# Who scales the gathered tiles 8 to 22, and how wide they are gathered

## The edit

Tiles 20 to 22 become narrow, so nine wide tiles are left. Of tiles 8 to 22, VectorE scales the even ones and GpSimd the odd ones. 24 gathers are issued ahead of the first scatter. The buffer of scaled tiles keeps 20 places, and both engines now wait for a place.

```diff
-    EARLY = 20
-    UNSCATTERED = 27
+    EARLY = 23
+    ALTERNATE = 8
+    UNSCATTERED = 24
+    SCALED = 20
...
-        scaled = sb("scaled", [P, EARLY, D])
+        scaled = sb("scaled", [P, SCALED, D])
...
+        def by_dve(t):
+
+            return t >= EARLY or t >= ALTERNATE and t % 2 == 0
+
+        def wait_scaled(eng, t):
+
+            late = [by_dve(n) for n in range(t + 1)].count(True)
+            if by_dve(t):
+                eng.wait_ge(scaled_late, late)
+            else:
+                eng.wait_ge(scaled_ready, t + 1 - late)
...
                 pool.wait_ge(gather_in[t % AHEAD], 16 * (t // AHEAD + 1))
-                g.tensor_scalar(scaled[:, t, :], rows[:, t, 0:D], rows[:, t, AT_C:AT_C + 1], None, ALU.mult).then_inc(scaled_ready, 1)
+                wait_for(pool, turn_done, t - SCALED + 1)
+                g.tensor_scalar(scaled[:, t % SCALED, :], rows[:, t, 0:D], rows[:, t, AT_C:AT_C + 1], None, ALU.mult).then_inc(scaled_ready, 1)
...
                 gather(t)
-                if SCALE_LAG <= t < EARLY + SCALE_LAG:
+                if t >= SCALE_LAG and not by_dve(t - SCALE_LAG):
                     scale(t - SCALE_LAG)
...
             def turn_rows(t):
-                if t < EARLY:
-                    pe.wait_ge(scaled_ready, t + 1)
-                else:
-                    pe.wait_ge(scaled_late, t - EARLY + 1)
+                wait_scaled(pe, t)
                 wait_for(pe, rowsT_ready, t)
-                t_.transpose(bank[ZT][:, 0:P], scaled[:, t % EARLY, :], ident[:, :]).then_inc(turn_done, 1)
+                t_.transpose(bank[ZT][:, 0:P], scaled[:, t % SCALED, :], ident[:, :]).then_inc(turn_done, 1)
...
+                if 0 <= s + LOOK + 2 < NT and by_dve(s + LOOK + 2):
+                    scale(s + LOOK + 2)
                 if EARLY <= s + LOOK + 2 < NT:
-                    scale(s + LOOK + 2)
                     add_base(s + LOOK + 2)
```

More of the change, by code:

```diff
@@ L1034, in scale @@
                 dve.wait_ge(gather_in[t % AHEAD], 16 * (t // AHEAD + 1))
-                dve.wait_ge(turn_done, t - EARLY + 1)
-                v_.tensor_scalar(scaled[:, t % EARLY, :], rows[:, t, 0:D], rows[:, t, AT_C:AT_C + 1], None, ALU.mult).then_inc(scaled_late, 1)
+                wait_for(dve, turn_done, t - SCALED + 1)
+                v_.tensor_scalar(scaled[:, t % SCALED, :], rows[:, t, 0:D], rows[:, t, AT_C:AT_C + 1], None, ALU.mult).then_inc(scaled_late, 1)
             def add_base(t):
```

## What the kernel has to compute

```python
x = L0_attn_x                         # 16 x 256 x 128
xn = _layernorm(x)
# attention: q, k = elu(xn @ W.T) + 1
kv = jnp.einsum('bnhd,bnhm->bhdm', k, v)
out = numerator / (denominator + EPS)
out = out.reshape(b, n, d) @ Wo.T
# experts, the tokens sorted by assign = argmax(xn @ centroids.T)
h = _layernorm(xs, ln_g[e], ln_b[e])
h = jax.nn.relu(h @ w1[e].T + b1[e])
ye = xs + h @ w2[e].T + b2[e]
out_sorted = alpha * y + (1.0 - alpha) * xs
# result: x + attention + experts
```

## The kernel as it stood

| what | us |
|---|---|
| median of 3 runs | 161.94 (160.39 to 163.58) |
| the profiled execution | 162.0 |
| its span | 160.2 |
| TensorE matmuls busy | 142.8 |
| GpSimd busy | 119.2 |
| VectorE busy | 108.8 |
| ScalarE busy | 101.9 |

### Its profile

The page is one execution under the profiler, slowest core; times in us unless marked ns, Lnnn a source line. Parts: engine busy times, 40 slices in busy tenths (PEclk is TensorE's granted clock), DMA queues, the critical chain, the costliest instruction groups (busy, mean ns, idle before and its releaser), DMA issues.

```text
span 160.2 us, 4739 instructions
## 1 busy us (share of the span) xinstructions
PE 142.8 (89%) x1138; PEld 135.2 (84%) x1138; DVE 108.8 (68%) x390; ACT 101.9 (64%) x334; POOL 119.2 (74%) x148
## 2 busy tenths in 40 slices
PE   3987999999999999999998269969899999999970
PEld 3976998989887989999998269958899999999960
DVE  3999988996899979876563042545577766565431
ACT  7547889997386778586663233554667666566630
POOL 7647977899569868879886767878877887545553
PEclk9999999999999999999999965999999999999997
DMA  4999100899922899996899455766888788721001
GB/s 151 326 327 416 37 2 0 288 331 264 211 43 60 261 308 330 316 309 171 226 272 325 133 151 140 131 166 143 172 171 177 158 193 170 181 67 39 33 33 33
DMA packets 26601, 29.10 MB, mean 182 GB/s; under 512 B 3024, under 2 KB 20432, under 8 KB 26448
## 3 DMA queue, kind: packets, MB, share of 16 engines
q1 hardware_dynamic: 21808, 23.69, 47.1%
q0 software_dynamic: 4480, 5.05, 18.8%
q10 hardware_dynamic: 288, 0.07, 0.2%
HBM read 18.18 MB, written 10.62 MB: 180 GB/s over the span
## 4 chain that ended last, share of the span: by engine, by line
PE 61%; DVE 11%; ACT 9%; issue 6%; POOL 5%; another core or an unknown queue 2%; DMA 2%; ACTq 1%; SPq 0%; DVEq 0%
PE bank L749 23%; PE bank L761 21%; POOL feat_k L446 4%; PE bank L731 4%; DVE stats L814 4%; PE bank L710 3%; PE bank L741 2%; PE bank L629 2%; ACT k_exp L541 2%; ACT hT L574 2%; PE bank L696 2%; PE bank L720 2%; DMA x<-in_x 2%; DVE xn L862 2%
## 5 line engine op out<-in xcount | busy, mean ns | idle before, releaser
L574 ACT ACTIVATE hT<-bank,b 128x128 f32<-128x128 f32 x156 | 44.8, 370 | 29.8 <-PE bank L749 21.0
L761 PE MATMUL bank<-w,hT 128*128 x312 | 43.6, 284 | 6.0 <-ACT hT L574 5.4
L761 PEld LDWEIGHTS bank<-w,hT 128*128 128x128 f32 x312 | 38.7, 195 | 7.8 <-issue 7.1
L749 PE MATMUL bank<-zT,feat_k 128*128 128x128 f32 x312 | 42.9, 282 | 0.0
L749 PEld LDWEIGHTS bank<-zT,feat_k 128*128 128x128 f32 x312 | 39.6, 199 | 0.0
L409 POOL DMA_INDIRECT out<-rows,token_at x20 | 31.5, 1576 | 7.9 <-DVE rows L1086 4.6
L396 POOL DMA_INDIRECT rows<-z_rows,token_at x20 | 20.3, 1016 | 4.8 <-issue 3.5
L1076 DVE TENSOR_TENSOR weight<-own,rows 128x1 f32<-128x1 f32 x39 | 6.2, 158 | 22.1 <-PE bank L761 15.2
L1071 DVE TENSOR_SCALAR zT<-xn,ln_g,ln_b 128x128 f32 x39 | 13.7, 353 | 9.6 <-issue 8.1
L1086 DVE SCALAR_TENSOR_TENSOR rows<-y_own,weight,rows 128x128 f32 x39 | 13.8, 355 | 7.9 <-DVE y_own L1078 4.3
L417 POOL DMA_INDIRECT out<-rows,token_at x12 | 11.6, 965 | 10.3 <-DVE rows L1086 10.0
(11 more groups left out here) (125 smaller groups left out, 256.3 us busy)
## 6 DMA issues: line engine op xcount, KB each, us to landing
feat_k<-in_w1T SPq DMA_DIRECT2D x39, 256.0 KB
z_rows<-xn SPq DMA_DIRECT2D x4, 528.0 KB, 5.2
z_base_rows<-xn SPq DMA_DIRECT2D x8, 264.0 KB
x<-in_x SPq DMA_DIRECT2D x8, 256.0 KB, 4.9
w<-in_w2T SPq DMA_DIRECT2D x1, 2048.0 KB, 9.8
z_base_rows<-x SPq DMA_DIRECT2D x16, 128.0 KB
out<-x SPq DMA_DIRECT2D x8, 256.0 KB
b<-in_b SPq DMA_DIRECT2D x1, 512.0 KB, 5.4
```

The costliest lines, as they stand in the source:

```text
L574: last = a.activation(hT[:, par, c * P:(c + 1) * P], bank[hidden_bank(s)][:, c * P:(c + 1) * P], ACT.Relu, bias=b1[:, c, bass.ds(e, 1)])
L749: last = t_.matmul(bank[hidden_bank(s)][:, c * P:(c + 1) * P], w1_now[:, s % W1_RING * FC + c, :], zT[:, s % ZT_RING, :], start=True, stop ...
L761: last = t_.matmul(bank[y_bank(s)][:, 0:D], hT[:, par, c * P:(c + 1) * P], w2[:, bass.ds(e * (FC * D) + c * D, D)], start=(c == 0), stop=( ...
```

## A guess before measuring

TensorE's expert steps were taken to bound the kernel, with a DMA-queueing stall from 88 us. Fewer bytes (1.2 us) and less low clock (0.5 us) made 161.9 less 1.7, so 160.2 us, range 156.5 to 163.3.

## Measured

Run time went up by 2.1%.

The changed kernel takes 166.6 us (median of 10 runs, 163.55 to 168.37), the kernel before 162.9 us (10 runs, 160.39 to 163.91). The ratio is 1.0213, with a 95% interval from 1.0119 to 1.0308: slower, clear of the noise, by about 2%; whether it is over or under 2% the interval leaves open. The profiled execution took 166.56 us, its span is 164.8 us. Busy times hardly move: TensorE 143.4 us for 142.8, GpSimd 117.6 for 119.2, VectorE 109.9 for 108.8. The loss lies in waits.

A forecast was written before the change was run, and what follows sets the result against it.

The forecast's parts named there:

- slower the least likely: Whole kernel: chance 0.09 of ending slower, against 0.63 for within 2% and 0.28 for faster by over 2%.
- The cause given to the stall of the kernel before: TensorE, 88 to 95 us: stands because of queueing at DMA engines 91 to 98% busy from 80 to 88 us.
- the term of 1.2 us for fewer bytes: By 88 us: three narrow gathers and one wide replace five wide, 0.34 MB for 0.67, taking 1.2 us off the path.
- 0.5 us for the clock: Behind TensorE's stall, to 100 us: perhaps 0.5 us less at the low granted clock.
- GpSimd relieved ahead of the first scatter: Five scales and three gathers fewer: ready near 82.5 us instead of 90.87, waits for step 7; 3 us gained off path.
- VectorE's eight scales of 0.3 us fit its idle time: VectorE: the eight scales, 0.3 us each, fit into its idle time.
- The way it could end slower: After the first scatter: eight gather-scatter pairs, not five, each 3.2 us; steps stay 0.7 us longer: about 165.5 us; slower 0.09.
- The end: Kernel's end: stays the last step plus the 0.96 us scatter.

## Afterwards

### Why the prediction was wrong

The forecast was 160.2 us, range 156.5 to 163.3, with slower the least likely; it measured 166.6 us.

**The main cause.** With VectorE scaling every other tile, GpSimd issues its gathers in twos 1.31 us apart instead of one every 1.85 us or so, and indirect DMAs that start that close hold back TensorE's semaphore signals. These signals tell VectorE and ScalarE that a matmul is done. Both then wait for matmuls that, by the trace, are done, TensorE waits for them, and its clock falls behind the longest early stall (0.57 from 84 to 88 us). When GpSimd was given a useless operation of a scale's size for each of the seven even tiles 8 to 20, ahead of the first scatter, and nothing else was changed, the kernel took 158.7 us instead of 166.6. With the scales themselves back on GpSimd it took 159.3 us, beside 162.7 for the kernel before. So the alternation costs some 7 us by the medians, about 5 by the ratios (1.0213 for the changed kernel, 0.9897 for this one); the rest of the change, which leaves no gather unspaced ahead of the first scatter, is not shown to gain (ratio 0.9897, interval 0.9717 to 1.0077), and costs little at most.

Over nine profiled kernels, from 60 us on, of the TensorE signals whose matmul ended during an indirect DMA that had started under 1.45 us after the one before it, 164 of 188 were more than 0.2 us late; of the others, 69 of 624. The stretch before the first scatter, 60 to 84.5 us, has 0 late of 31 in the kernel before, 19 of 31 in the changed one, 0 of 27 with the pace put back. (These are the signals whose update could be matched; some records are missing.) That the close DMAs cost the time is shown by these runs; that they do it by holding the signals is read from the trace.

Set against the kernel before, the early loss is only moved: in the two profiles step 33 ended at 147.7 and at 148.3 us, and all but 0.6 of the 4.6 us between them came in the last five steps, of which more below.

**The cause given to the stall of the kernel before** was the step that failed. The prediction took the stall from 88 to 95 us (TensorE was busy 2.4 us of the first six) for queueing behind DMA engines 91 to 98% busy. It was the last five of the 27 gathers, which had no scale between them: they and the scatter behind them start 1.25 to 1.8 us apart. With these spaced by throwaway operations and all transfers kept, TensorE worked through 84 to 92 us beside DMA engines 95% busy, and step 16 ended 9.1 us earlier. (That kernel as a whole took 161.3 us, no less than the kernel before: it lost the time again at the end, as told below.) From this error followed the term of 1.2 us for fewer bytes and 0.5 us for the clock, in place of which the kernel got 3.7 us slower by the medians; and what counted in the change, that it makes more gathers follow each other closely, was booked as relief.

**GpSimd relieved ahead of the first scatter.** It was to be ready near 82.5 us and then wait for step 7. It was ready at 84.3 and waited 8.2 us. (Its own terms, five scales of 0.87 us and three gathers of 1.25, give 82.8 and not 82.5.) That it would wait was right, and that this gains nothing; that freeing it costs nothing was wrong. Step 0 already ended 1.1 us later than before, and step 4 took 4.8 us for 1.9.

**VectorE's eight scales of 0.3 us fit its idle time.** This held: with them kept and GpSimd's pace restored the kernel took 158.7 us, as fast as with the scales back on GpSimd (159.3). Five of them are new work for VectorE (17 scales where it did 12).

**The way it could end slower** was eight pairs of gather and scatter, each 3.2 us, with longer steps beside them, for 165.5 us. The time is near, the reason is not: with the eight pairs and the scales on GpSimd the kernel took 159.3 us. Within a pair the scatter follows the gather by 1.3 us, and steps beside the pairs did take 3.1 us at times. But steps 7 to 16 together took 21.9 us with the eight pairs and the scales on GpSimd, and 30.4 us in the kernel before with its five pairs and its unspaced gathers.

**The end.** It was to stay the last step plus 0.96 us. But three more of the scatters are added ones, which take 1.55 us where a whole one takes 0.96, and three more gathers stand among the scatters. GpSimd was behind and issued whole scatters 1.26 to 1.29 us apart to catch up: the last five steps took 13.5 us instead of 9.4. With only these scatters spaced they took 9.4 us again, though GpSimd then ended last and the time was 165.7 us. Other kernels have this in store too. With the early stall of the kernel before removed, its lead at step 33 shrank from 6.5 to 1.3 us in one step of 7.2 us, beside whole scatters started 1.26 us apart; no run spaced those, so that they are the cause there too is argued, not shown. The changed kernel with GpSimd's pace restored lost time in a step of 6.0 us there, and kept its early lead all the same.

What stays open is what in the chip holds the signals. The Trainium skill, "DMA: Bandwidth & Descriptors", section "SWDGE vs HWDGE vs iDMA", says that GpSimd writes the descriptors of its DMAs into rings that lie in SBUF and that the DMA engines drain. Contention there would be a guess; no run here shows it. Nor did a run part the distance between two DMAs from the length of the operation between them; a memset of 0.12 us between the DMAs left their distance at 1.31 us and the signals late, which shows only that an operation as such is not enough. The useless operations ahead of the first scatter also waited for a gather to land, though only one of seven waited long (0.89 us); those between the whole scatters had no such wait. And added scatters 1.85 us apart mostly left TensorE alone (7 of 144 signals late), so a limit lies somewhere between 1.3 and 1.85 us here, if it is one.

### What to carry to other kernels

Before work is taken off an engine that also issues DMAs, ask how closely its DMAs will then follow one another, and look at waits of the other engines that end "remote", or long after the matmul they wait for. A busy DMA share beside a stall is no proof: see whether the stall is there when the same bytes move at another pace, and whether it is also there where the share is 15%. A lead won in the middle is only kept if the engine that ends the kernel can follow at a pace that doesn't itself disturb.

### What the runs showed of the hardware that was not expected

- In the changed kernel TensorE's semaphore updates came up to 3.4 us behind the matmul's reported end while its next matmuls were still being issued, and several then arrived within 0.1 us of each other.
- Signals are that late beside indirect DMAs that GpSimd starts about 1.3 us apart (164 of 188 signals late), seldom beside added scatters 1.85 us apart (7 of 144). Of the changed kernel's 47 late signals 14 came within 0.1 us of the end of such a DMA instruction (110.22 beside 110.16, 116.58 beside 116.61 us). No update of ScalarE was found late by over 0.2 us in the kernel before or the changed one.
- 0.6 us of useless work on GpSimd for each of seven tiles made the kernel 7.9 us faster by the medians (166.6 and 158.7).
- The stall needs no heavy traffic: in the kernel before with its gathers spaced, TensorE was busy 1.92 of 4.00 us (140 to 144 us) with the DMA engines 15% busy.
